# Attention loops written out; layer 3 projects keys and values once for each pair of groups that share them

**Profile.** How to read it: one execution, slowest core, us unless ns; L and a number is a source line. 1 busy time by engine, 2 the same in 40 slices (tenths; PEclk the granted TensorE clock), 3 DMA queues, 4 the chain that set the end, 5 groups by cost and what they waited for, 6 DMA issues and landing times. The chain is left out here.

```text
span 4631.6 us, 94470 instructions
## 1 busy us (share of the span) xinstructions
PE 4135.4 (89%) x31130; PEld 2724.9 (59%) x31130; DVE 2718.7 (59%) x9169; ACT 2653.5 (57%) x5899; POOL 284.6 (6%) x328
## 2 busy tenths in 40 slices
PE   6989989887965699997999999999759999999997
PEld 4555655655743466764666666666536566666665
DVE  5656666654444311114766767677687767677666
ACT  1767777782341133334766757677327757577674
POOL 1111111110031000000000000000120000000000
PEclk7999999998987799998999999999879999999998
DMA  2000000001000000000000000000000000000000
GB/s 71 2 2 2 2 2 2 2 2 47 1 1 0 1 1 0 0 0 22 6 8 7 6 7 8 6 7 6 1 4 8 6 7 7 5 8 6 6 7 19
DMA packets 22140, 35.10 MB, mean 8 GB/s; under 512 B 4313, under 2 KB 18530, under 8 KB 21218
## 3 DMA queue, kind: packets, MB, share of 16 engines
q1 hardware_dynamic: 21730, 29.94, 2.1%
HBM read 27.84 MB, written 2.10 MB: 6 GB/s over the span
## 5 line engine op out<-in xcount | busy, mean ns | idle before, releaser
L580 ACT COPY pT_L<-ps_t 128x512 f32<-128x512 f32 (+1 forms) x1280 | 644.0, 546 | 670.3 <-PE ps_t L379 663.3
L572 ACT ACTIVATE sc_L<-sc_L,low_L 128x128 f32<-128x128 f32 (+7 forms) x1024 | 796.5, 780 | 25.9 <-DVE low_L L479 21.8
L379 PE MATMUL ps_t<-ident,sc_L 128*128 128x128 f32 x4608 | 661.5, 280 | 31.2 <-DVE sc_L L489 21.5
L379 PEld LDWEIGHTS ps_t<-ident,sc_L 128*128 128x128 f32 x4608 | 509.5, 141 | 283.7 <-issue 184.4
L368 PE MATMUL ps_s<-kT_L,qT_L 64*128 64x512 f32 (+3 forms) x3072 | 647.0, 523 | 2.5 <-issue 1.7
L394 PE MATMUL ps_o<-pT_L,vv_L 128*64 128x256 f32 (+1 forms) x5120 | 554.5, 363 | 5.0 <-DVE oT_L L493 5.0
L489 DVE TENSOR_SCALAR sc_L<-sc_L,rinv_L 128x128 f32<-128x128 f32 (+7 forms) x1024 | 486.1, 517 | 18.3
L394 PEld LDWEIGHTS ps_o<-pT_L,vv_L 128*64 128x64 f32 x5120 | 347.9, 137 | 235.2 <-issue 63.6
L1168 PEld LDWEIGHTS ps_o<-f_w,hid_F 128*128 128x128 f32 x3328 | 393.2, 192 | 64.7 <-issue 59.3
L368 PEld LDWEIGHTS ps_s<-kT_L,qT_L 64*128 64x128 f32 x3072 | 249.7, 186 | 300.5 <-issue 174.4
L473 DVE TENSOR_SCALAR_CACHE_REDUCE sc_L<-ps_s 128x512 f32<-128x512 f32 x512 | 332.4, 687 | 146.2 <-PE ps_s L368 146.1
(11 more groups left out here) (330 smaller groups left out, 5283.5 us busy)
## 6 DMA issues: line engine op xcount, KB each, us to landing
wbuf_L<-in_wqkv SPq DMA_DIRECT2D x64, 192.0 KB, 2.3
f_w<-in_f_w SPq DMA_DIRECT2D x2, 2304.0 KB, 10.7
f_w<-in_f_w SPq DMA_DIRECT2D x2, 1024.0 KB, 7.1
out_x<-x SPq DMA_DIRECT2D x4, 512.0 KB, 3.2
wmod<-in_wmod SPq DMA_DIRECT2D x1, 1536.0 KB, 6.7
w_out<-in_w_out SPq DMA_DIRECT2D x2, 512.0 KB, 4.4
cos<-in_cos SPq DMA_DIRECT2D x1, 512.0 KB, 5.2
sin<-in_sin SPq DMA_DIRECT2D x1, 512.0 KB, 6.3
```

Source lines behind the costliest of these rows:

```text
L379: mm = nc.tensor.transpose(TURNED[c % 2][:, (q * H + h) * P:(q * H + h + 1) * P], t.sc[:, i % SLOTS, h, (k + q) * P:(k + q + 1) * P], t.id ...
L572: nc.scalar.activation(t.sc[:, i % SLOTS, h, 0:w], t.sc[:, i % SLOTS, h, 0:w], ACT.Exp, bias=t.low[:, r:r + 1], scale=-1.0, accum_out=t.rs ...
L580: nc.scalar.copy(t.pT[:, i // 2 % 2, k * H:(k + m) * H, (i % 2) * P:(i % 2 + 1) * P], TURNED[c % 2][:, 0:m * H * P].rearrange("p (j c) -> ...
```

**Starting point.**

| | before |
|---|---|
| median of 3 runs | 4636.08 us (4635.05 to 4640.13) |
| the profiled execution's own time | 4633.44 us |
| its span | 4631.6 us |
| mean granted TensorE clock | 0.951 |
| busy over the span: TensorE, VectorE, ScalarE | 89%, 59%, 57% |
| instruction packets (two queues) | 219 + 191, 5.15 MB |

**Reference program.**

```python
NUM_HEADS, HEAD_DIM, NUM_KV_HEADS = 16, 64, 4
q = (x @ Wq.T).reshape(B, T, 16, 64)
k = (x @ Wk.T).reshape(B, T, 4, 64)
v = (x @ Wv.T).reshape(B, T, 4, 64)
# query heads 4*j .. 4*j+3 use key/value head j
att = softmax(causal(q @ k.T * 64 ** -0.5))
y = (att @ v) @ Wo.T
```

**Modification.**

`paired_attention` gets a parameter `shared`, the number of neighbouring groups with the same keys and values: 1 in layer 2, 2 in layer 3. A group whose number is no multiple of it has only its two query units, in the same steps as before (3 and 6); its keys and values are those of the group before it, and the side of `kT` and `vv` is chosen by `n // shared % 2`. Units are counted in tables made when the program is built, so the semaphore values are constants. For that the loops over batches and groups are written out as straight-line code for all engines but GpSimd, and layer 0's loop over batches as well. The DMA of a group's weights is unchanged in size.

```diff
-def paired_attention(nc, t, layer, groups, w_dram):
+def paired_attention(nc, t, layer, groups, w_dram, shared):
...
-    UNITS = [("k", 0), ("q", 0), ("v", 0), ("k", 1), ("q", 1), ("v", 1)]
-    NU = len(UNITS)
-    UNIT_AT = {s: s - 2 for s in range(2, NT)}
+    UNIT_AT = {("k", 0): 2, ("q", 0): 3, ("v", 0): 4, ("k", 1): 5, ("q", 1): 6, ("v", 1): 7}
+    UNITS_OF = [[unit for unit in UNIT_AT if n % shared == 0 or unit[0] == "q"] for n in range(B * groups)]
+    ORDER = [(n, kind, c) for n in range(B * groups) for kind, c in UNITS_OF[n]]
+    MADE = {u: k + 1 for k, u in enumerate(ORDER)}
+    KQ_READ = {u: k + 1 for k, u in enumerate([u for u in ORDER if u[1] != "v"])}
+    V_READ = {u: k + 1 for k, u in enumerate([u for u in ORDER if u[1] == "v"])}
...
-        def await_unit_read(pe, n, u):
-            kinds = [kind for kind, _ in UNITS[:u + 1]]
-            if kinds[u] == "v":
-                pe.wait_ge(t.v_read, n * kinds_total[1] + kinds.count("v"))
+        def await_unit_read(pe, u):
+            if u[1] == "v":
+                pe.wait_ge(t.v_read, V_READ[u])
             else:
-                pe.wait_ge(t.kq_read, n * kinds_total[0] + u + 1 - kinds.count("v"))
-
-        kinds_total = (4, 2)
-
-        def unit_bank(u):
-            return SCORES[u // 2 % 2][u % 2]
+                pe.wait_ge(t.kq_read, KQ_READ[u])
+
+        def units_at(n, s):
+            return [(n, kind, c) for kind, c in UNITS_OF[n] if UNIT_AT[kind, c] == s]
+
+        def last_unit(n):
+            return (n,) + UNITS_OF[n][-1]
+
+        def first_units():
+            return [((0,) + u, SCORES[k // 2 % 2][k % 2]) for k, u in enumerate(UNITS_OF[0])]
+
+        def kv_side(n):
+            return n // shared % 2
 
         def half(h):
             return slice(h * D, (h + 1) * D)
 
         def over_batches(start, group, finish, eng):
-            def batch(b, next_b):
-                n = b * groups
-                group(n, 0, 0, True, False, None)
-                group(n + 1, 1, 1, False, False, None)
-                with eng.Fori(1, groups // 2 - 1) as pair:
-                    for side in (0, 1):
-                        group(n + (pair * 2 + side), pair * 2 + side, side, False, False, None)
-                group(n + (groups - 2), groups - 2, 0, False, False, next_b)
-                group(n + (groups - 1), groups - 1, 1, False, True, next_b)
+            start()
+            for b in range(B):
+                next_b = b + 1 if b + 1 < B else None
+                for g in range(groups):
+                    group(b * groups + g, g, g % 2, g == 0, g == groups - 1, next_b if g >= groups - 2 else None)
                 finish(b, next_b)
-
-            start()
-            with eng.Fori(0, B - 1) as b:
-                batch(b, b + 1)
-            batch(B - 1, None)
...
-                with sp.Fori(0, B) as b:
-                    with sp.Fori(0, groups) as g:
-                        sp.wait_ge(t.unit_done, (b * groups + g) * NU + 1)
-                        sp.dma_start(t.wbuf[:, :], w_dram[ds(g, 1), :, :].rearrange("a p n -> (a p) n"))\
-                            .then_inc(t.w_here, 16)
+                for n in range(B * groups):
+                    sp.wait_ge(t.unit_done, (MADE[last_unit(n - 1)] if n else 0) + 1)
+                    sp.dma_start(t.wbuf[:, :], w_dram[n % groups, :, :]).then_inc(t.w_here, 16)
...
-                def unit_ahead(n, u, next_b):
-                    if u == 0:
+                def unit_ahead(u, next_b):
+                    n, kind, c = u
+                    if (kind, c) == UNITS_OF[n][0]:
                         pe.wait_ge(t.w_here, n * 16 + 16)
                         if next_b is not None:
                             pe.wait_ge(t.hT_ready, next_b * NCH + NCH)
-                        await_unit_read(pe, n - 1, NU - 1)
-                    else:
-                        await_unit_read(pe, n, u - 1)
-                    unit(n, u, MISC)
+                    await_unit_read(pe, ORDER[MADE[u] - 2])
+                    unit(u, MISC)
 
                 def scores(n, c, side):
                     i, k0, k1 = chunks[c]
-                    if i == 0:
-                        await_unit_read(pe, n, 1)
-                    elif i == 4 and k0 == 0:
-                        await_unit_read(pe, n, 4)
+                    if i in (0, 4) and k0 == 0:
+                        await_unit_read(pe, (n, "q", i // 4))
                     pe.wait_ge(t.ev_done, n * (2 * NQ) + (2 * c - 2 + EV0))
                     for h in range(H):
                         mm = nc.tensor.matmul(SCORES[c % 2][h][:, 0:k1 - k0], t.qT[half(h), side, i * P:(i + 1) * P],
-                                              t.kT[half(h), side, k0:k1], start=True, stop=True)
+                                              t.kT[half(h), kv_side(n), k0:k1], start=True, stop=True)
                     mm.then_inc(t.qk_done, 1)
...
-                def values(n, j, side):
+                def values(n, j):
                     K = 2 * j + 2
                     pe.wait_ge(t.copied, n * NTC + (turns_of[2 * j + 1][-1] + 1 + CP0))
-                    if j == 0:
-                        await_unit_read(pe, n, 2)
-                    elif j == 2:
-                        await_unit_read(pe, n, 5)
+                    if j in (0, 2):
+                        await_unit_read(pe, (n - n % shared, "v", j // 2))
                     pe.wait_ge(t.o_done, n * PAIRS + (j + O0))
                     for k in range(K):
                         q0 = 0 if k < K - 1 else P
                         for h in range(H):
-                            mm = nc.tensor.matmul(VALUES[half(h), q0:2 * P], t.vv[:, side, k, half(h)],
+                            mm = nc.tensor.matmul(VALUES[half(h), q0:2 * P], t.vv[:, kv_side(n), k, half(h)],
                                                   t.pT[:, j % 2, k * H + h, q0:2 * P], start=(k == 0), stop=(k == K - 1))
                     mm.then_inc(t.pv_done, 1)
...
-                def unit(n, u, side, ps):
-                    kind, c = UNITS[u]
+                def unit(u, ps):
+                    n, kind, c = u
                     if kind == "v":
-                        dve.wait_ge(t.unit_done, n * NU + (u + 2))
-                        nc.vector.tensor_copy(t.vv[:, side, 4 * c:4 * c + 4, :], ps.rearrange("p (j c) -> p j c", c=C))\
+                        dve.wait_ge(t.unit_done, MADE[u] + 1)
+                        nc.vector.tensor_copy(t.vv[:, kv_side(n), 4 * c:4 * c + 4, :], ps.rearrange("p (j c) -> p j c", c=C))\
                             .then_inc(t.v_read, 1)
...
-                def unit(n, u, side, ps):
-                    kind, c = UNITS[u]
+                def unit(u, ps):
+                    n, kind, c = u
                     cols = slice(c * CHUNK, (c + 1) * CHUNK)
                     if kind != "v":
-                        act.wait_ge(t.unit_done, n * NU + (u + 2))
+                        act.wait_ge(t.unit_done, MADE[u] + 1)
                     if kind == "q":
-                        nc.scalar.mul(t.qT[:, side, cols], ps, -D ** -0.5).then_inc(t.kq_read, 1)
+                        nc.scalar.mul(t.qT[:, n % 2, cols], ps, -D ** -0.5).then_inc(t.kq_read, 1)
                     elif kind == "k":
-                        nc.scalar.copy(t.kT[:, side, cols], ps).then_inc(t.kq_read, 1)
+                        nc.scalar.copy(t.kT[:, kv_side(n), cols], ps).then_inc(t.kq_read, 1)
...
@@ -773,16 +767,12 @@
                 pe.wait_ge(t.copied, n * NTC + (c + 1 + CP0 - (0 if m is n else NTC)))
 
         def over_batches(start, group, finish, eng):
-            def batch(b, next_b):
-                n = b * G
+            start()
+            for b in range(B):
+                next_b = b + 1 if b + 1 < B else None
                 for g in range(G):
-                    group(n + g, g, g % 2, g == 0, g == G - 1, next_b if g >= G - 2 else None)
+                    group(b * G + g, g, g % 2, g == 0, g == G - 1, next_b if g >= G - 2 else None)
                 finish(b, next_b)
-
-            start()
-            with eng.Fori(0, B - 1) as b:
-                batch(b, b + 1)
-            batch(B - 1, None)
...
-            paired_attention(nc, t, 2, 8, dram["wqkv2"])
+            paired_attention(nc, t, 2, 8, dram["wqkv2"], 1)
...
-            paired_attention(nc, t, 3, 8, dram["wqkv3"])
+            paired_attention(nc, t, 3, 8, dram["wqkv3"], 2)
```

More of the change, by code:

```diff
@@ L337, in _ @@
             def _(pe):
-                def unit(n, u, ps):
-                    kind, c = UNITS[u]
+                def unit(u, ps):
+                    n, kind, c = u
                     if kind == "v":
@@ L401, in norm_ahead @@
                     else:
-                        await_unit_read(pe, n, NU - 1)
+                        await_unit_read(pe, last_unit(n))
                     pe.wait_ge(t.ln_xn, b * NT + 4 * (c + 1))
@@ L411, in start @@
                     pe.wait_ge(t.w_here, 16)
[L412 to L417, removed]
```

(26 more changed lines are left out.)

**Outcome.** Change in run time: -1.8%.

| | before | after |
|---|---|---|
| median | 4635.57 us (4630.23 to 4640.13) | 4554.35 us (4549.09 to 4555.44) |
| ratio | | 0.9824, 95% interval 0.9813 to 0.9836 |
| the profiled execution's own time | 4633.44 us | 4555.21 us |
| span | 4631.6 us | 4553.1 us |
| mean granted clock | 0.951 | 0.952 |

The median before is that of the runs beside the new kernel's. The kernel is 81.2 us faster. Its 320 matmuls fewer are the 32 key units of two and the 32 value units of eight. The other 10,000 instructions that went are 320 weight loads and, for the most part, the loops' register arithmetic.

The account below looks back on a forecast made before the run. The prediction took TensorE to bound layer 3's attention. Its terms, 62 (projections) + 4 (value-copy waits) + 10 (loops) - 8 (given back), made 68 us gained, so 4568 us, range 4548 to 4590.

Parts of the forecast that it names:

- 58 us net to the sharing: Layer 3: 62 us of projections plus 4 us of value-copy waits gone, less 8 us given back.
- TensorE is the limit in layer 3's attention: Layer 3, second batch: TensorE busy 258.38 of 263 us, so work leaving its queue shortens the end almost one for one.
- 64 projections at 0.975 us, so 62 us: Layer 3: 16 groups lose two key (0.95 us) and two value projections (1.00 us) each, 62 us off TensorE.
- 4 us of waits for the value copy: Layer 3: half of TensorE's 8.2 us of waits for VectorE's copy of the values goes.
- 8 us given back to VectorE's evacuations and latencies: Layer 3: steps where VectorE's evacuations of the widest score rows nearly match TensorE's step show waits, plus fixed latencies; 8 us lost.
- Loops: 12 us of waits on issue, counted as 10: Jumps back removed: TensorE's issue waits, 5.3 us in layer 0, 3.3 in layer 3, layer 2 alike; 10 us counted.
- at most 5.3: Layer 0: TensorE's waits on issue from jumps back, 5.3 us, of which other waits may take the place.
- Straight-line code that stalls on its fetch, 4755 us: Rival, whole kernel: a quarter of 410 instruction packets cost TensorE 1.8 us each, adding 185 us; little chance, slower 0.02.

**Why the prediction was right, and which terms were off.**

The forecast was 4568 us, in a range of 4548 to 4590, and 4554.35 us were measured: 81 us gained where 68 were forecast. The direction and the range were right. That the total came near was luck in part: the loops gave 37 us more than forecast and the sharing 22 us less, and the two errors met.

**The main cause.** Two causes add up, and the larger is the removal of the long jumps back, which the forecast had as the smaller. With the loops written out and every projection kept, the kernel took 4590.38 us, 47 us less than before; with the sharing added it took 4554.35 us, 36 us less again. The forecast gave 10 us to the loops and 58 us net to the sharing.

**TensorE is the limit in layer 3's attention: right.** It was busy 1117 of 1152 us there before and 1061 of 1105 us after.

**64 projections at 0.975 us, so 62 us: too large; 4 us of waits for the value copy: right.** Between the kernel with the loops alone and the change, TensorE's work in layer 3 fell by 51.5 us and its waits for the value copy by 4.5. The price was the distance from the start of a projection to the start of what follows. When it goes, the piece ahead of it keeps TensorE longer: six transposes ahead of a projection hold it 0.71 us before, and 0.80 us after, ahead of scores. The forecast also took the dearer of the two value projections, 1.00 us, for both; the one in the middle of the group holds TensorE 0.90 us. A key projection in step 2 gave 0.86 us (1.66 to 0.80 us from the start of the turns to the start of the scores). With every wait on ScalarE's copies removed by a new order, a group with four projections fewer went from 32.97 to 29.55 us, 3.4 us and not 4.1.

**8 us given back to VectorE's evacuations and latencies: too small, and mostly on another engine.** About 20 us were given back: 14.5 in waits for ScalarE's copies and 5.7 in waits for VectorE. The projections stood between the second and the third turn of a row, and the third turn needs the bank that ScalarE empties after the first. The projection filled just the time of that copy. Without it TensorE's waits for ScalarE's copies went from 1.4 to 15.9 us, and a group gave 2.64 us, or less beside the ends of a batch. When scores were put into the gap, the waits were 1.2 us and the kernel took 4543.99 us, 10.4 us less than the change. For VectorE the forecast was near: the waits for its row scaling rose from 7.4 us with the loops alone to 11.4 with the sharing, and new ones of 1.7 us stand ahead of the scores.

**Loops: 12 us of waits on issue, counted as 10: the largest error, a factor of four to five.** The step that failed is the pricing of a jump by TensorE's wait on issue alone, 1.6 us. With only the loop over batches written out in layers 2 and 3 the kernel took 4613.73 us, 23.6 us less, so one of those four jumps costs about 5.9 us (4.7 to 5.9 by the lengths of the batches in the traces). The trace shows the parts at a boundary of layer 2: TensorE's queue spends 3.3 to 3.6 us in the branch, of which 1.57 us are seen as a wait on issue. VectorE stands still at its own jump too: its next instruction comes 2.8 us behind the branch, where the branch itself shows 0.06 us, and TensorE waits 1.4 us more for VectorE than with the loop written out. With the two gaps the granted clock falls from 2.4 to 1.2 GHz: 0.83 as the mean of 20 us at two of the four jumps and 0.91 at the other two, so 6.8 and 3.6 us at half clock, where it stays at 1.00 without the jump. With only the loop over pairs of groups written out there was no difference (ratio 1.0008, interval 0.9998 to 1.0017), so the short jumps cost nothing. Nor do values in registers in layers 2 and 3: a group lasts 32.97 us inside the loops and written out.

**Layer 0.** With its loop alone put back into the change the kernel took 4576.12 us, 21.8 us more, where the forecast had counted at most 5.3. About 10 us of that lie at the two jumps, with the same long branch and about 10 us at half clock behind each. The other 12 us come bit by bit in the looped batches and their cause stays open. They aren't the aftermath of the jumps alone, since about 3 us come in the first batch, before any jump. TensorE's queue has 837 arithmetic instructions on registers there, and they may be it, but no run took them away while a jump stayed.

**Straight-line code that stalls on its fetch, 4755 us: it didn't happen.** Instruction packets went from 219 and 191 to 229 and 149, and a batch of layer 2 lasts 281.8 us with the pairs of groups in a loop and with everything written out. Of TensorE's waits on issue in layer 2 the 3.2 us at the jumps are gone; the 1.7 us listed after stand at the output projection, where before 2.4 us were put down to VectorE.

**What to carry to other kernels.**

Price a loop by what happens behind its jump on every engine, and look at the granted clock in the 20 us after it; the wait on issue was a quarter of it here. A short inner loop can be free while a long outer one isn't, so look, before writing out either, at the branch's own record on the queue of the limiting engine, and on the other engines at the time from the branch to the next record. Work that is taken off the limiting engine may have been covering another engine's latency: look at what stood on both sides of it, and at which buffer the next piece waits for, before counting its full length, and put other ready work in its place.

**What was not expected of the hardware.**

A jump back over a whole batch stopped every one of the three engines for about 3 us. On TensorE's queue the time stands in the branch itself, 3.3 to 3.9 us. On VectorE's and ScalarE's the branch shows 0.04 to 0.08 us, and the next record follows 2.7 to 3.1 us later on VectorE and 2.4 to 2.8 us later on ScalarE. A jump back over two groups took 0.21 to 0.23 us on TensorE's queue, with the next record 0.19 to 0.28 us behind the branch on the other two. What makes the long one so slow (its distance, or the number of instructions behind it) was not tried. At a batch boundary where TensorE had gaps of 1.6 and 1.8 us with 1.5 us of work between them, the granted clock fell to 1.2 GHz for 6.8 us; at the next one, with gaps of 1.6 and 1.8 us again, it fell for 3.6 us, and with one gap of 0.35 us in the same place it stayed at 2.4 GHz.
